# Order and depth of the first loads in a transformer-layer kernel: x on its own queue, weights behind it

**Trace summary.** The page is one execution under the profiler, slowest core; times in us unless marked ns, Lnnn a source line. Parts: engine busy times, 40 slices in busy tenths (PEclk is TensorE's granted clock), DMA queues, the critical chain, the costliest instruction groups (busy, mean ns, idle before and its releaser), DMA issues.

```text
span 2370.9 us, 29341 instructions; the slowest of 8 cores (2363.6 to 2370.9 us)
## 1 busy us (share of the span) xinstructions
PE 2202.8 (93%) x11456; PEld 1104.7 (47%) x11456; DVE 870.1 (37%) x1562; ACT 441.3 (19%) x640; POOL 127.1 (5%) x196
## 2 busy tenths in 40 slices
PE   2999999999996369999999999999999988999999
PEld 2646556556644124444444444444444433444444
DVE  4635555555554434412223213521412385000000
ACT  3633332332331210311111111111111100000000
POOL 0000000000000150000000000000000100000000
PEclk9999999999998579999999999999999999999999
DMA  8355545554547436544444444444444545575661
GB/s 216 125 87 104 90 85 97 89 94 86 93 76 175 106 69 107 181 80 77 71 72 71 74 79 79 71 72 71 74 78 80 83 87 89 76 146 90 134 114 54
DMA packets 189944, 225.48 MB, mean 95 GB/s; under 512 B 156272, under 2 KB 156400, under 8 KB 174832
## 3 DMA queue, kind: packets, MB, share of 16 engines
q0 software_dynamic: 24576, 142.62, 34.8%
q1 hardware_dynamic: 165232, 80.98, 14.5%
HBM read 303.26 MB, written 16.78 MB: 135 GB/s over the span
## 4 chain that ended last, share of the span: by engine, by line
PE 83%; DVE 7%; DMA 5%; ACT 2%; issue 2%; DVEq 0%; SPq 0%; ACTq 0%; POOLq 0%
PE pfd L531 18%; PE pfd L533 18%; PE pfd L564 17%; PE pfd L390 7%; PE pfd L377 7%; PE pfd L502 5%; PE pfd L380 4%; DMA arena<-arena 4%; PE pfd L464 3%; PE pfd L448 3%; DVE arena L790 2%; DVE arena L734 2%; ACT arena L634 1%; DVE arena L792 1%; DMA arena<-x 1%
## 5 line engine op out<-in xcount | busy, mean ns | idle before, releaser
L531 PE MATMUL pfd<-arena 128*128 128x512 bf16 x2048 | 777.4, 380 | 5.3 <-ACT arena L644 4.9
L533 PE MATMUL pfd<-arena 128*128 128x512 bf16 x2048 | 777.4, 380 | 0.0
L564 PE MATMUL pfd<-arena 128*128 128x512 bf16 x2048 | 446.6, 381 | 16.5 <-DVE arena L792 16.4
L783 DVE TENSOR_TENSOR arena<-arena,pfd 128x512 bf16<-128x512 bf16 x128 | 88.0, 688 | 640.4 <-ACT arena L667 640.4
L564 PEld LDWEIGHTS pfd<-arena 128*128 128x128 bf16 x2048 | 201.1, 98 | 261.8 <-issue 23.2
L531 PEld LDWEIGHTS pfd<-arena 128*128 128x128 bf16 x2048 | 200.6, 98 | 247.8 <-issue 7.0
L533 PEld LDWEIGHTS pfd<-arena 128*128 128x128 bf16 x2048 | 200.6, 98 | 242.2 <-issue 1.4
L390 PE MATMUL pfd<-arena 128*128 128x256 bf16 x2048 | 236.4, 274 | 5.4 <-ACT arena L606 4.6
L377 PE MATMUL pfd<-arena 128*128 128x512 bf16 x1024 | 231.3, 381 | 2.7 <-DMA arena<-wk 2.7
L634 ACT ACTIVATE arena<-pfd,arena 128x256 bf16<-128x256 f32 (+7 forms) x128 | 156.3, 1221 | 391.1 <-DVE arena L734 343.6
L667 ACT ACTIVATE arena<-pfd 128x512 bf16<-128x512 f32 x128 | 76.5, 597 | 773.8 <-PE pfd L533 773.8
(11 more groups left out here) (55 smaller groups left out, 954.2 us busy)
## 6 DMA issues: line engine op xcount, KB each, us to landing
arena<-w POOLq DMA_DIRECT2D x64, 1024.0 KB, 8.1
arena<-w POOLq DMA_DIRECT2D x64, 512.0 KB, 6.7
arena<-x SPq DMA_DIRECT2D x16, 1024.0 KB, 6.8
arena<-wv POOLq DMA_DIRECT2D x8, 1024.0 KB, 9.3
arena<-wk POOLq DMA_DIRECT2D x8, 1024.0 KB, 9.8
arena<-wq POOLq DMA_DIRECT2D x8, 1024.0 KB, 8.8
arena<-wo POOLq DMA_DIRECT2D x4, 2048.0 KB, 14.7
arena<-x POOLq DMA_DIRECT2D x4, 2048.0 KB, 20.2
```

The source lines that it names most:

```text
L531: e.matmul(pf(2 * (n % 2)), w[:, dc * 128:(dc + 1) * 128], rhs, start=(dc == 0), stop=(dc == NDC - 1))
L533: ins = e.matmul(pf(2 * (n % 2) + 1), w[:, D + dc * 128:D + (dc + 1) * 128], rhs, start=(dc == 0), stop=(dc == NDC - 1))
L564: ins = e.matmul(pf(4 * half + q), hid[place[block_order[4 * part + i]]][:, half * 512 + q * 128:half * 512 + (q + 1) * 128], ring[c % n_r ...
```

**Starting point.**

| | before |
|---|---|
| time, median of 3 (us) | 2377.28 (2374.05 to 2676.91) |
| the profiled execution's own time (us) | 2372.46 |
| its span, slowest core (us) | 2370.9 |
| TensorE busy | 2202.8 us, 93% |
| VectorE busy | 870.1 us, 37% |
| ScalarE busy | 441.3 us, 19% |
| share of TensorE in the chain that ended last | 83% |
| share of DMA in that chain | 5% |

**Reference program.**

```python
x = x + attention(layernorm(x))        # B 4, T 2048, D 2048, 16 heads of 128, causal
x = x + ffn(layernorm(x))
# attention: q, k, v = h @ w_q + b_q, h @ w_k + b_k, h @ w_v + b_v
#            softmax(q k^T / sqrt(128), masked) @ v, then @ w_o + b_o
# ffn:       hidden = silu(h W1^T) * (h W3^T)     (8192 wide)
#            fwht(hidden) @ W2^T                   (normalised Walsh-Hadamard transform)
```

**Patch.** x has SyncE's queue to itself and seven buffers in place of four (three lie in regions that are used later; the K buffers, the bias row of the output projection and some others move in the arena for that). The identity, the mask, the Hadamard matrix and the three bias vectors, packed into one tensor, are loaded from ScalarE's queue; TensorE waits for the identity alone. The first wv waits for tile 0, wk for tile 2, wq for tile 6. The load of the second output-projection weight waits for the bias adds in place of an attention product.

```diff
-        kT_g = [view((4 + 8 * i) * KB, BF16, 2 * T) for i in range(2)]
+        kT_g = [view(192 * KB, BF16, 2 * T), view(4 * KB, BF16, 2 * T)]
...
-        xrow = [view(136 * KB + 8 * KB * i, F32, D) for i in range(4)]
+        xrow = [view(at * KB, F32, D) for at in (136, 144, 152, 160, 56, 64, 4)]
+        n_x = len(xrow)
-        bob_s = view(4 * KB, F32, D)
+        bob_s = view(192 * KB, F32, D)
...
 @block.sync
-            load_x(0)
-            e.dma_start(out=identb[:, :], in_=idb_h[:, :]).then_inc(d_const, 16)
-            e.dma_start(out=bq_s[:, :], in_=bq_h[:, :]).then_inc(d_const, 16)
-            e.dma_start(out=bk_s[:, :], in_=bk_h[:, :]).then_inc(d_const, 16)
-            load_x(1)
-            e.dma_start(out=bv_s[:, :], in_=bv_h[:, :]).then_inc(d_const, 16)
-            e.dma_start(out=mask_sb[:, :], in_=mask_h[:, :]).then_inc(d_const, 16)
-            e.dma_start(out=h128_s[:, :], in_=h128_h[:, :]).then_inc(d_const, 16)
-            load_x(2)
-            load_x(3)
-            for tc in range(4, NTC):
-                e.wait_ge(v_ap1, tc - 3)
-                e.wait_ge(a_ap1, tc - 3)
+            for tc in range(n_x):
+                load_x(tc)
+            for tc in range(n_x, NTC):
+                e.wait_ge(v_ap1, tc - n_x + 1)
+                e.wait_ge(a_ap1, tc - n_x + 1)
                 load_x(tc)
...
 @block.gpsimd
                 if g == 0:
+                    e.wait_ge(d_x[0], 16)
                     e.dma_start(out=wv_s[:, :], in_=wv_h[rows, :]).then_inc(d_wv, 16)
+                    e.wait_ge(d_x[2], 16)
...
                 e.dma_start(out=wk_s[:, :], in_=wk_h[rows, :]).then_inc(d_wk, 16)
+                if g == 0:
+                    e.wait_ge(d_x[6], 16)
...
                 e.dma_start(out=wq_s[:, :], in_=wq_h[rows, :]).then_inc(d_wq, 16)
...
-            e.wait_ge(p_av, 2 * NH - 1)
+            e.wait_ge(g_xb, 32)
             e.dma_start(out=wo_sv[1][:, :], in_=wo_h[128:256, :]).then_inc(d_wo[1], 16)
...
 @block.tensor
-            e.wait_ge(d_const, 96)
+            e.wait_ge(d_ident, 16)
...
 @block.scalar
+            e.dma_start(out=identb[:, :], in_=idb_h[:, :]).then_inc(d_ident, 16)
+            e.dma_start(out=bqkv_s[:, :], in_=bqkv_h[:, :]).then_inc(d_const, 16)
+            e.dma_start(out=mask_sb[:, :], in_=mask_h[:, :]).then_inc(d_const, 16)
+            e.dma_start(out=h128_s[:, :], in_=h128_h[:, :]).then_inc(d_const, 16)
```

More of the change, by code:

```diff
@@ L107, in build_nc @@
     wo_h = nc.dram_tensor("wo", [4 * 128, 16 * 512], F32, kind="ExternalInput").ap()
-    bq_h = nc.dram_tensor("bq", [128, 16], F32, kind="ExternalInput").ap()
-    bk_h = nc.dram_tensor("bk", [128, 16], F32, kind="ExternalInput").ap()
+    bqkv_h = nc.dram_tensor("bqkv", [128, 48], F32, kind="ExternalInput").ap()
     bob_h = nc.dram_tensor("bob", [128, D], F32, kind="ExternalInput").ap()
-    bv_h = nc.dram_tensor("bv", [128, 16], F32, kind="ExternalInput").ap()
     w13_h = nc.dram_tensor("w13", [NHB * 128, 2 * D], F32, kind="ExternalInput").ap()
@@ L158, in build_nc @@
         h128_s = view(256, BF16, 128)
-        bq_s = view(512, F32, 16)
-        bk_s = view(576, F32, 16)
-        bv_s = view(640, F32, 16)
+        bqkv_s = view(512, F32, 48)
+        bq_s, bk_s, bv_s = (bqkv_s[:, 16 * i:16 * (i + 1)] for i in range(3))
         eps_col = view(704, F32, 1)
@@ L175, in build_nc @@
         rs2 = view(2432, F32, NQC)
-        kT_g = [view((4 + 8 * i) * KB, BF16, 2 * T) for i in range(2)]
[L179 to L182, removed]
+        kT_g = [view(192 * KB, BF16, 2 * T), view(4 * KB, BF16, 2 * T)]
+        qT_g = [view((12 + 4 * i) * KB, BF16, 2 * TQ) for i in range(2)]
+        v_g = [view((20 + 8 * i) * KB, BF16, NTC * 256) for i in range(2)]
+        pr = [view((36 + 4 * i) * KB, BF16, T) for i in range(3)]
+        ptT = [view(48 * KB, BF16, 8 * 512), view(56 * KB, BF16, 16 * 512)]
         ptT3 = [ptT[i].rearrange("p (c q) -> p c q", q=512) for i in range(2)]
@@ L216, in sem @@
             return es.enter_context(nc.semaphore(name))
-        d_const = sem("d_const")
-        d_x = [sem(f"d_x{i}") for i in range(4)]
+        d_ident, d_const = sem("d_ident"), sem("d_const")
+        d_x = [sem(f"d_x{i}") for i in range(n_x)]
         d_wq, d_wk, d_wv = sem("d_wq"), sem("d_wk"), sem("d_wv")
@@ L252, in load_x @@
             def load_x(tc):
-                e.dma_start(out=xrow[tc % 4][:, :],
-                            in_=x_h[tc * 128:(tc + 1) * 128, :]).then_inc(d_x[tc % 4], 16)
-            load_x(0)
-            e.dma_start(out=identb[:, :], in_=idb_h[:, :]).then_inc(d_const, 16)
-            e.dma_start(out=bq_s[:, :], in_=bq_h[:, :]).then_inc(d_const, 16)
-            e.dma_start(out=bk_s[:, :], in_=bk_h[:, :]).then_inc(d_const, 16)
-            load_x(1)
-            e.dma_start(out=bv_s[:, :], in_=bv_h[:, :]).then_inc(d_const, 16)
-            e.dma_start(out=mask_sb[:, :], in_=mask_h[:, :]).then_inc(d_const, 16)
-            e.dma_start(out=h128_s[:, :], in_=h128_h[:, :]).then_inc(d_const, 16)
-            load_x(2)
-            load_x(3)
-            for tc in range(4, NTC):
-                e.wait_ge(v_ap1, tc - 3)
-                e.wait_ge(a_ap1, tc - 3)
+                e.dma_start(out=xrow[tc % n_x][:, :],
+                            in_=x_h[tc * 128:(tc + 1) * 128, :]).then_inc(d_x[tc % n_x], 16)
+            for tc in range(n_x):
[3 more added lines that the diff above has]
+                e.wait_ge(a_ap1, tc - n_x + 1)
                 load_x(tc)
@@ L599, in _ @@
                         e.wait_ge(p_ln1, t - 2)
-                    e.activation(out=xln[t % 3][:, 1024:2048], in_=xrow[t % 4][:, 1024:2048], func=AF.Identity,
+                    e.activation(out=xln[t % 3][:, 1024:2048], in_=xrow[t % n_x][:, 1024:2048], func=AF.Identity,
                                  scale=rs1[:, t:t + 1], bias=nb1[:, t:t + 1]).then_inc(a_ap1, 1)
@@ L683, in _ @@
                 if i < NTC:
-                    e.wait_ge(d_x[i % 4], 16 * (i // 4 + 1))
+                    e.wait_ge(d_x[i % n_x], 16 * (i // n_x + 1))
                     for q in range(4):
                         at = (i % 2) * 24 + q * 6
-                        e.bn_stats(bn1[:, at:at + 6], xrow[i % 4][:, q * 512:(q + 1) * 512]).then_inc(v_bn1, 1)
+                        e.bn_stats(bn1[:, at:at + 6], xrow[i % n_x][:, q * 512:(q + 1) * 512]).then_inc(v_bn1, 1)
                     e.wait_ge(v_bn1, 4 * i + 4)
@@ L699, in _ @@
                         e.wait_ge(p_ln1, t - 2)
-                    e.tensor_scalar(out=xln[t % 3][:, 0:1024], in0=xrow[t % 4][:, 0:1024], scalar1=mean, scalar2=rs,
+                    e.tensor_scalar(out=xln[t % 3][:, 0:1024], in0=xrow[t % n_x][:, 0:1024], scalar1=mean, scalar2=rs,
                                     op0=ALU.subtract, op1=ALU.mult).then_inc(v_ap1, 1)
                 if i == 4:
-                    e.wait_ge(d_const, 96)
+                    e.wait_ge(d_const, 48)
                     e.tensor_scalar(out=bqs_s[:, :], in0=bq_s[:, :], scalar1=SCALE, scalar2=None,
@@ L869, in prep_in_maps @@
     w2 = np.ascontiguousarray(w2.reshape(4, 16, 4, 128, 512).transpose(0, 1, 3, 2, 4).reshape(64 * 128, 4 * 512))
-    bq = np.ascontiguousarray(np.asarray(L0_attn_b_q, dtype=np.float32).reshape(16, 128).T)
-    bk = np.ascontiguousarray(np.asarray(L0_attn_b_k, dtype=np.float32).reshape(16, 128).T)
+    bqkv = np.ascontiguousarray(np.concatenate(
+        [np.asarray(b, dtype=np.float32).reshape(16, 128) for b in (L0_attn_b_q, L0_attn_b_k, L0_attn_b_v)]).T)
     bob = np.ascontiguousarray(np.broadcast_to(
         np.asarray(L0_attn_b_o, dtype=np.float32).reshape(1, D), (128, D)))
-    bv = np.ascontiguousarray(np.asarray(L0_attn_b_v, dtype=np.float32).reshape(16, 128).T)
     h128 = _hadamard(128).astype(bf)
@@ L891, in prep_in_maps @@
         in_maps.append(dict(
-            x=xc, wq=wq, wk=wk, wv=wv, wo=wo, bq=bq, bk=bk, bob=bob, bv=bv,
+            x=xc, wq=wq, wk=wk, wv=wv, wo=wo, bqkv=bqkv, bob=bob,
             w13=w13, w2=w2, maskt=masks[half], h128=h128, identb=identb,
```

**After the run.** The kernel needs nearly the same time, 0.41% less.

The changed kernel takes 2366.31 us (median of 6, 2365.84 to 2367.40) against 2376.04 us before on the same chip: ratio 0.9959, 95% interval 0.9949 to 0.9969, that is 7 to 12 us.

The account below looks back on a forecast made before the run. The prediction took TensorE's wait for x in the first 60 us as the bound. With 13 us gained there and nothing from the wait moved to the bias adds, 2377 - 13 = 2364 us, range 2350 to 2375.

Parts of the forecast that it names:

- Bound: First 60 us: TensorE waits for x; an earlier first K group moves the rest forward, 13 us.
- The second tile is slow: Start, x's queue: the second x tile takes 29.33 us, queued behind identb and two small constants, some 7.5 us each.
- Landings and the 13 us: First 60 us: x tiles 0 to 6 land at 6 to 39 us, first K group near 44 instead of 57.4.
- Behind the first K group x is hardly waited for: After the first K group: TensorE and the evictions set the pace, and the rest only moves forward.
- The wait moved to the bias adds: Attention tail: the bias adds follow the attention product in program order already, so the moved wait gives nothing.
- The low clock: First eight tiles and their K and Q groups: TensorE stays slow, 16 us of gap given back, about 2382 us.

**Why the prediction was right, and where its steps were off.**

The main cause: holding the first weights back. With that alone the kernel went to 2366.82 us (ratio 0.9965, interval 0.9952 to 0.9979); with the other two parts and no hold it stayed at 2376.01 (0.9998, 0.9986 to 1.0009). In the kernel before all three weights of 1 MB are sent at once, at 1.55, 2.22 and 2.74 us, and share the DMA engines with the first four x tiles (issues: count, KB, us to landing):

```profile
arena<-wv POOLq DMA_DIRECT2D x1, 1024.0 KB, 14.8
arena<-wk POOLq DMA_DIRECT2D x1, 1024.0 KB, 21.6
arena<-wq POOLq DMA_DIRECT2D x1, 1024.0 KB, 29.9
```

So the fourth tile (tile 3) is there only near 36 to 40 us, wherever the small loads stand: by 36 us 7.3 MB had moved in the kernel before, about four tiles and three weights, and with the constants moved and no hold the tile came at 38 to 40 us. TensorE can compute nothing without x, and needs two of the weights much later: wk was in at 23.8 us and first used at 57.40, wq was in at 32.6 and first used near 84 us.

- *Bound: TensorE waits for x in the first 60 us, and a gain there moves everything behind forward.* Right. The first K group went from 57.40 to 48.40 us, and the end of the stage from 128.53 to 119.31: the 9 us won at the first K group are still there 70 us later. The time fell by 9.7 us, and the mean span of a core by 9.3.
- *The second tile is slow because small constants stand before it, each some 7.5 us behind weights.* Right as to the second tile, wrong as to what it holds up. With the constants moved and no hold it landed at 18 to 20 us in place of 31 to 33, and the first K group still started at 55.2 us on the mean of the cores (56.6 before). Two waits lay one behind the other: VectorE working off its tiles from 31 to 33 us at 4 us each, and the bytes of three weights ahead of tile 3. Removing the first alone uncovers the second about 1 us below it. Removing the second removes both, since the constants were slow only while weights ran: with the hold alone, and the constants still in x's queue, the first K group started at 48.3 us.
- *Landings and the 13 us.* The mechanism held and the size was off: the gain at the first K group was 9.0 us, not 13. The landings as predicted and as measured: tile 0 at 6, measured 8.64; tile 1 at 9, measured 12.24; tile 2 at 19, measured 18.38; tile 3 at 22, measured 27.86; tile 4 at 33, measured 35.19; tile 5 at 36, in by 38.86. The miss begins with the first tiles: tile 0 came no earlier than in the kernel before (8.51 us), and the prediction gives no row for its 6. The prediction also let wv be done when wk was sent at 19 us. It landed after 25 us (TensorE waited for it until 25.65), so tile 3 shared with both weights, but that moved bytes only between tiles 3 and 4: tiles 2 to 4 with two weights took 12.24 to 35.19, 23 us, against 3 x 3.1 + 2 x 7.4 = 24. Of the 4.4 us between the predicted start of the K group (44) and 48.40, tile 5 is 2.9 us. Another 0.9 us is VectorE, which had work until 39.80 and began tile 5 only then; the remaining 0.6 us lie in the steps from there to the K group. wq, put at about 50, was in at 58.4 us, before its first use.
- *Behind the first K group x is hardly waited for.* True with seven buffers. With four buffers, the weights held and the constants moved, VectorE waited 4.81 us for tile 8 on the slowest core, and the stage ended 2.4 us later on the mean of the cores. The prediction had no price for the depth.
- *The wait moved to the bias adds gives nothing.* Right: the second output-projection weight is sent when the adds end, in both kernels (at 862.82 before, 857.40 after, lead 5.4 us, less than the start's).
- *The low clock as the way to a slower end.* The prediction's way to about 2382 us was a TensorE that stays slow through the first eight tiles. The slow groups came and cost nothing. The V groups of tiles 0, 1 and 2 took 3.57, 3.33 and 2.82 us, in bursts between waits for x, but the one of tile 3 took 1.91, before the first K group. Up to there VectorE and ScalarE, not TensorE, were the last to be done with a tile: that V group began at 46.44 us, after 0.50 us of waiting for ScalarE.

The page "DMA: Bandwidth & Descriptors" of the Trainium skill, in "Issuing engines are not separate DMA queues", says that loads started from different engines run on the same 16 DMA engines and interleave. The runs agree: moving the constants to another engine's queue, with seven x buffers, gave a ratio of 0.9998, delaying the weights alone 0.9965. Its section "Queues, rings and completion order" says that a DMA engine goes round its queues packet by packet. That fits the small loads: one of 8 KB took 6.8 us from issue to landing without weights beside it and 21.6 with them.

**What to carry to other kernels.**

When the start of a kernel waits for loads, list the bytes that must land before the first useful work and send everything else behind them with a wait; here x had a queue to itself, and its fourth tile still came no sooner while the weights ran on another. Read the whole row of landings, not the longest wait: here a first wait was cut by 13 us and the work behind it moved by one, because the next loads were bound by the same bytes. Deeper buffers showed their worth only after that, where a later tile had to share with a weight that was put off.

**What the runs showed of the hardware.**

The windows view of the changed kernel (busy time of each engine, granted TensorE clock, DMA share, GB/s):

```profile
0.00:20.00 20.00, 1.87 (x16) 1.63 (x16) 8.10 (x17) 3.11 (x4) 1.41 (x6) 1.00 0.84 227
20.00:40.00 20.00, 10.49 (x64) 7.67 (x64) 10.13 (x25) 8.11 (x10) 0.00 (x0) 1.00 1.01 266
40.00:60.00 20.00, 18.18 (x149) 12.85 (x151) 17.41 (x39) 14.02 (x19) 0.53 (x1) 0.91 1.01 291
```

From 20 to 40 us the granted clock reads 1.00, the 2.4 GHz level, while the V groups there took 3.57 and 3.33 us against 1.91 later, nearly the ratio of that level to the one of 1.2 GHz. TensorE had been idle for 4.28 and 3.41 us before the transposes that precede these groups. The column does not show the slow groups; the durations do. The page "TensorE: Matmul & The Clock Gate" of the Trainium skill, in "The HAM clock gate", has it that the engine starts throttled and that activity releases it. The durations agree with that, the column does not.

A load of 8 KB costs next to nothing by itself and some 7 to 8 us beside the weights. In the same queue and order, identb, bq and bk landed at 8.6, 16.6 and 24.1 us with the weights running, and at 7.1, 7.5 and 9.3 us with them held back. That every small packet stood behind one of a weight fits these numbers; it was not measured by itself.
